# The loads of the first layer norm of a transformer layer: seven row buffers, constants on another queue, weights between the rows

### What does this kernel compute?

```python
def layernorm(x):
    m, v = jnp.mean(x, -1, keepdims=True), jnp.var(x, -1, keepdims=True)
    return (x - m) / jnp.sqrt(v + 1e-5)

def attn(h):                              # causal, 16 heads
    q, k, v = h @ w_q + b_q, h @ w_k + b_k, h @ w_v + b_v
    weights = softmax(mask(q @ k.T / sqrt(128)))
    return (weights @ v) @ w_o + b_o

def ffn(h):
    hidden = silu(h @ W1.T) * (h @ W3.T)
    return fwht(hidden) @ W2.T            # fwht: Walsh-Hadamard transform

x = x + attn(layernorm(x))
x = x + ffn(layernorm(x))
```

### What was edited?

The rows of x go alone on the sync queue, through seven buffers, and a buffer is loaded again when its row is normalized. The five constants are issued by ScalarE. The three weights of the first group are issued by GpSimd after rows 1, 3 and 5 have come, and the biases of v after them. The scaling of the q bias moves into step 2 of VectorE's loop, and ScalarE waits for it in step 7.

```diff
--- before.py
+++ after.py
@@ -183,7 +183,7 @@
 
         xlnT = view(8 * KB, BF16, NDC * T)
         xlnT3 = xlnT.rearrange("p (c t) -> p c t", c=NDC)
-        xrow = [view((72 + 8 * i) * KB, F32, D) for i in range(4)]
+        xrow = [view(o * KB, F32, D) for o in (72, 80, 88, 96, 180, 188, 196)]
         xln = [view(o * KB, BF16, D) for o in (140, 144, 152, 156)]
         xsq = [view((160 + 4 * i) * KB, BF16, D) for i in range(2)]
 
@@ -229,7 +229,7 @@
 
 
         s_const, s_bvb = sem("const"), sem("bvb")
-        s_x = [sem(f"x{i}") for i in range(4)]
+        s_x = [sem(f"x{i}") for i in range(7)]
         s_wq, s_wk, s_wv = sem("wq"), sem("wk"), sem("wv")
         s_wo = [sem(f"wo{i}") for i in range(4)]
         s_res, s_bob = sem("res"), sem("bob")
@@ -283,16 +283,11 @@
 
         @block.sync
         def _(e):
-            e.dma_start(out=identb[:, :], in_=idb_h[:, :]).then_inc(s_const, 16)
-            e.dma_start(out=h128_s[:, :], in_=h128_h[:, :]).then_inc(s_const, 16)
-            e.dma_start(out=bq_s[:, :], in_=bq_h[:, :]).then_inc(s_const, 16)
-            e.dma_start(out=bk_s[:, :], in_=bk_h[:, :]).then_inc(s_const, 16)
-            e.dma_start(out=mask_s[:, :], in_=mask_h[:, :]).then_inc(s_const, 16)
             for tc in range(NTC):
-                if tc >= 4:
-                    e.wait_ge(v_xlnT, tc - 3)
-                e.dma_start(out=xrow[tc % 4][:, :],
-                            in_=x_h[tc * 128:(tc + 1) * 128, :]).then_inc(s_x[tc % 4], 16)
+                if tc >= 7:
+                    e.wait_ge(v_xln, tc - 6)
+                e.dma_start(out=xrow[tc % 7][:, :],
+                            in_=x_h[tc * 128:(tc + 1) * 128, :]).then_inc(s_x[tc % 7], 16)
 
             e.wait_ge(t_proj, len(proj))
             for t in range(NQC):
@@ -329,10 +324,10 @@
 
         @block.gpsimd
         def _(e):
+            for tc, dst, src, s in ((1, w_s[0], wk_h, s_wk), (3, w_s[1], wq_h, s_wq), (5, w_s[2], wv_h, s_wv)):
+                e.wait_ge(s_x[tc], 16)
+                e.dma_start(out=dst[:, :], in_=src[0:128, :]).then_inc(s, 16)
             e.dma_start(out=bvb_s[:, :], in_=bvb_h[:, :]).then_inc(s_bvb, 16)
-            e.wait_ge(s_x[3], 16)
-            for dst, src, s in ((w_s[0], wk_h, s_wk), (w_s[1], wq_h, s_wq), (w_s[2], wv_h, s_wv)):
-                e.dma_start(out=dst[:, :], in_=src[0:128, :]).then_inc(s, 16)
             for g in range(1, NG):
 
                 for k, (src, s, n_before) in enumerate((
@@ -634,9 +629,6 @@
                 ins.then_inc(s_done, 1)
 
             e.memset(eps_col[:, :], EPS).then_inc(v_ones, 1)
-            e.wait_ge(s_const, 16 * 5)
-            e.tensor_scalar(out=bq_s[:, :], in0=bq_s[:, :], scalar1=SCALE, scalar2=None,
-                            op0=ALU.mult).then_inc(v_bq, 1)
 
             def add_v(it):
                 g, kind, tc, _ = proj[it]
@@ -653,10 +645,14 @@
             for s in range(23):
                 if s < NTC:
                     moments(s, a_stat, v_var)
+                if s == 2:
+                    e.wait_ge(s_const, 16 * 5)
+                    e.tensor_scalar(out=bq_s[:, :], in0=bq_s[:, :], scalar1=SCALE, scalar2=None,
+                                    op0=ALU.mult).then_inc(v_bq, 1)
                 if 1 <= s <= NTC:
                     if s >= 5:
                         e.wait_ge(t_xln, s - 4)
-                    apply(s - 1, a_sd, xrow[(s - 1) % 4][:, :], xln[(s - 1) % 4][:, :], v_xln)
+                    apply(s - 1, a_sd, xrow[(s - 1) % 7][:, :], xln[(s - 1) % 4][:, :], v_xln)
                 if 2 <= s <= NTC + 1:
                     e.wait_ge(t_xln, s - 1)
                     from_banks(xlnT3, s - 2, v_xlnT)
@@ -789,14 +785,20 @@
                                  func=AF.Identity, bias=bq_s[:, hc:hc + 1], scale=SCALE).then_inc(a_kq, 1)
 
 
+            e.dma_start(out=identb[:, :], in_=idb_h[:, :]).then_inc(s_const, 16)
+            e.dma_start(out=h128_s[:, :], in_=h128_h[:, :]).then_inc(s_const, 16)
+            e.dma_start(out=bq_s[:, :], in_=bq_h[:, :]).then_inc(s_const, 16)
+            e.dma_start(out=bk_s[:, :], in_=bk_h[:, :]).then_inc(s_const, 16)
+            e.dma_start(out=mask_s[:, :], in_=mask_h[:, :]).then_inc(s_const, 16)
             e.wait_ge(v_ones, 1)
-            e.wait_ge(v_bq, 1)
             for s in range(23):
                 if s < NTC:
-                    e.wait_ge(s_x[s % 4], 16 * (s // 4 + 1))
-                    sums(s, xrow[s % 4][:, :], xsq[s % 2][:, :], a_stat)
+                    e.wait_ge(s_x[s % 7], 16 * (s // 7 + 1))
+                    sums(s, xrow[s % 7][:, :], xsq[s % 2][:, :], a_stat)
                 if 1 <= s <= NTC:
                     root(s - 1, v_var, a_sd)
+                if s == 7:
+                    e.wait_ge(v_bq, 1)
                 if s >= 7:
                     evict_kq(2 * (s - 7))
                     evict_kq(2 * (s - 7) + 1)
```

### What did one profiled run look like?

One profiled execution on the slowest core, in us unless ns is written; L12 is line 12 of the kernel. 1 busy time (PEld: TensorE's weight loads), 2 busy tenths in 40 slices (PEclk: granted clock), 3 DMA queues, 4 the chain that ended last, 5 costly groups with the idle time before them and its releaser, 6 DMA issues.

```text
span 2495.9 us, 32945 instructions; the slowest of 8 cores (2478.2 to 2495.9 us)
## 1 busy us (share of the span) xinstructions
PE 2308.0 (92%) x12800; PEld 1200.8 (48%) x12800; DVE 900.0 (36%) x1522; ACT 495.2 (20%) x704; POOL 106.3 (4%) x145
## 2 busy tenths in 40 slices
PE   1799999999999858989999999999999979998998
PEld 1566565665665623434444444444444434443443
DVE  2435555555555662321214121731322184000000
ACT  4533323233233220321111111111111100000000
POOL 0000000000000033000000000000000000000000
PEclk9999999999999958999999999999999989999999
DMA  7322122121222266324344443443444574656421
GB/s 179 133 54 35 25 44 35 18 35 35 35 35 35 49 171 102 102 76 77 68 80 73 71 82 68 77 76 68 81 72 73 96 134 69 131 84 125 88 75 55
DMA packets 32981, 188.38 MB, mean 75 GB/s; under 512 B 4160, under 2 KB 4288, under 8 KB 12864
## 3 DMA queue, kind: packets, MB, share of 16 engines
q0 software_dynamic: 18000, 134.75, 32.2%
q1 hardware_dynamic: 14832, 51.53, 6.4%
HBM read 304.23 MB, written 16.78 MB: 129 GB/s over the span
## 4 chain that ended last, share of the span: by engine, by line
PE 84%; DMA 5%; DVE 5%; issue 3%; ACT 3%; DVEq 0%; SPq 0%; ACTq 0%
PE ps L573 36%; PE ps L416 21%; PE ps L601 14%; PE ps L487 3%; PE ps L468 3%; PE ps L454 3%; PE ps L526 2%; DMA out<-arena 2%; DMA arena<-x 2%; DMA arena<-x_spill 1%; ACT arena L768 1%; PE ps L557 1%; DVE arena L678 1%; DVE arena L735 1%; DVE arena L736 1%
## 5 line engine op out<-in xcount | busy, mean ns | idle before, releaser
L573 PE MATMUL ps<-arena 128*128 128x512 bf16 x4096 | 898.7, 380 | 7.5 <-DVE arena L711 5.3
L573 PEld LDWEIGHTS ps<-arena 128*128 128x128 bf16 x4096 | 401.5, 98 | 493.7 <-issue 13.4
L416 PE MATMUL ps<-arena 128*128 128x256 bf16 (+1 forms) x3648 | 609.1, 317 | 3.6 <-DVE arena L648 3.6
L601 PE MATMUL ps<-arena 128*128 128x512 bf16 x2048 | 455.7, 386 | 30.2 <-DVE arena L758 16.0
L416 PEld LDWEIGHTS ps<-arena 128*128 128x128 bf16 x3648 | 350.6, 98 | 166.6 <-issue 8.7
L601 PEld LDWEIGHTS ps<-arena 128*128 128x128 bf16 x2048 | 202.3, 99 | 283.5 <-issue 51.4
L743 DVE TENSOR_TENSOR arena<-arena,ps 128x512 bf16<-128x512 bf16 x128 | 87.9, 687 | 639.9 <-PE ps L573 639.9
L816 ACT ACTIVATE arena<-ps,arena 128x256 f32<-128x256 f32 (+7 forms) x128 | 156.3, 1221 | 426.7 <-DVE arena L687 426.7
L687 DVE TENSOR_REDUCE arena<-ps 128x1 f32<-128x256 f32 (+7 forms) x128 | 173.6, 1357 | 118.9 <-PE ps L456 118.2
L848 ACT ACTIVATE arena<-ps 128x512 bf16<-128x512 f32 x128 | 76.5, 597 | 564.9 <-PE ps L573 564.9
L758 DVE TENSOR_TENSOR arena<-arena,ps 128x512 f32<-128x512 f32 x32 | 22.0, 688 | 379.6 <-PE ps L601 303.3
(11 more groups left out here) (52 smaller groups left out, 787.8 us busy)
## 6 DMA issues: line engine op xcount, KB each, us to landing
arena<-w POOLq DMA_DIRECT2D x96, 1024.0 KB, 9.8
arena<-x SPq DMA_DIRECT2D x24, 1024.0 KB, 13.5
arena<-wk POOLq DMA_DIRECT2D x8, 1024.0 KB, 9.8
arena<-wq POOLq DMA_DIRECT2D x8, 1024.0 KB, 9.9
arena<-wv POOLq DMA_DIRECT2D x8, 1024.0 KB, 9.8
arena<-wo POOLq DMA_DIRECT2D x4, 2048.0 KB, 25.5
x_spill<-arena SPq DMA_DIRECT2D x8, 1024.0 KB, 4.1
arena<-x_spill SPq DMA_DIRECT2D x32, 256.0 KB, 5.9
```

The costliest lines, as they stand in the source:

```text
L416: ins = e.matmul(out, lhsT, rhs, start=(dc == 0), stop=(dc == NDC - 1))
L573: ins = e.matmul(pf(2 * (u % 2) + half)[:, :], w13_s[hb % 3][:, half * D + dc * 128:half * D + (dc + 1) * 128], xln2T3[:, dc, qb * 512:(qb ...
L601: ins = e.matmul(pf(t)[:, :], hid[loc[i]][:, t * 128:(t + 1) * 128], w2_s[m % 8][:, j * 512:(j + 1) * 512], start=(k == 0 and j == 0), sto ...
```

### How long did it take before?

| | before |
|---|---|
| time, median of 3 runs | 2498.5 us (2494.03 to 2500.37) |
| time of the profiled execution | 2497.49 us |
| its span, slowest core | 2495.9 us (cores: 2478.2 to 2495.9) |
| TensorE (PE) busy | 2308.0 us, 92% |
| VectorE (DVE) busy | 900.0 us, 36% |
| ScalarE (ACT) busy | 495.2 us, 20% |
| ends the chain of waits | PE 84%, DMA 5%, DVE 5%, issue 3%, ACT 3% |

### What was expected?

Up to the first score matmul, arriving rows of x, ScalarE's two passes per row and TensorE bound the kernel by turns. Saving 22 us before the projections and about 8 among them gave 30 us less: 2469 us, 2457 to 2483.

### Did it help?

New time over old: 0.9893, so faster.

The changed kernel takes 0.9893 of the time before (95% interval 0.9864 to 0.9921): 2471.44 and 2472.45 us against 2494.03 to 2501.98 us.

A forecast was written before the change was run, and what follows sets the result against it.

The forecast's parts named there:

- The time, 2469 us from 2457 to 2483: Whole kernel: 30 us less, 2469 us, within 2457 to 2483 us in 8 of 10 cases; faster by over 0.3%: 0.94.
- What this stage saves comes off the end whole: Up to the first score matmul at 172.32 us: nothing later is touched, so the saving should shorten the kernel in full.
- Rows 4 to 6 need no wait and fill the idle time of the transfers: Start of the kernel: these loads need no wait; before, ScalarE stood 14.82 us for row 4.
- The constants no longer stand ahead of x, so row 0 is there at 9 us: Start of the kernel: row 0 arrives at about 9 us (estimate); before, ScalarE started it at 16.12 us.
- The sixth transposes at 48 us, 22 us earlier: Where projections begin: ScalarE's pace gives 43 us, rows and weights to be moved make it 48, against 70.30 before.
- the 5 us put on for the transfers: Before the projections: 43 us raised to 48 because seven rows and two weights must by then have been moved.
- About 8 us among the projections: From projections to first score, 102 us before: later waits for x and some slow clock go, about 8 us.
- The constants land before they are used: Start of the kernel: constants trickling between 8 KB packets of x should arrive before use; no time cost was forecast.
- The other side: weights landing too late: First projections: wk, wq, wv each 15 us late, gain lost, 2513 us; slower by over 0.3% had chance 0.02.

### Why was the prediction right, and which steps of it were not?

The main cause of the gain is the number of row buffers. Before, the loads of the first four rows were nearly done at 20 us, the DMA engines were busy 20% of the next 5 us and 52% of the 5 us after, and row 4, asked for only once row 0's transposes were copied out (33.4 us), was not there before 48.84 us, behind three weights. The kernel before with nothing changed but seven buffers brought the first score matmul, with which attention begins, from 172.1 to 146.2 us and the time to 0.9896 [0.9873, 0.9918]; the whole change has 146.3 us and 0.9893. ("Sixth transposes" are those of row 5, after which the projections begin; their times and those of the first score are the middle of the undisturbed cores where they are given to a tenth of a us, and the slowest core's where to a hundredth.)

- *The time, 2469 us from 2457 to 2483.* Right: the two executions took 2471.44 and 2472.45 us; a gain of 30 us was forecast, 26 to 27 came.
- *What this stage saves comes off the end whole.* Right: from the first score to the end it is 2323.6 us before and 2323.8 after on the slowest core, and in the middle of the cores the first score and the end both come 25.8 us earlier.
- *Rows 4 to 6 need no wait and fill the idle time of the transfers.* Right in that their loads wait for no buffer, and this is the whole matter (ScalarE still stands for rows 4 and 5, as the next point tells): with four buffers put back into the changed kernel the first score went back to 165.6 us.
- *The constants no longer stand ahead of x, so row 0 is there at 9 us.* The 9 us were right (8.62), but the credit for it was wrong: the forecast counted 43 us to the sixth transposes from row 0's arrival and added 5 us for what must be moved. With row 0 at 8.62 us ScalarE stood 5.09 us for row 4 and 3.05 us for row 5, with the DMA engines busy all the time from 20 to 40 us; with the constants still ahead and seven buffers row 0 came at 14.78 us and ScalarE then did seven rows without a wait. The sixth transposes start at 50.9 us in the one and 48.2 in the other. The earlier row turned into waits for later rows.
- *The sixth transposes at 48 us, 22 us earlier.* It was 51.95 us, 18.35 us earlier; this is the term that was too large, by 3.65 us. ScalarE's pace alone would have given 43 us; the 5 us put on for the transfers were a guess that no row priced, and that 48 came this near is in part luck. ScalarE got row 5 at 39.72 us, and the chain behind it, two rows of sums and VectorE's order, takes 12.2 us to the transposes. The weights between the rows seem to be part of it: with them issued together after row 3, and the biases of v first, the transposes start at 48.4 us instead of 50.9 (47.9 to 50.5 and 49.3 to 53.2 over the cores).
- *About 8 us among the projections.* It was 7.84 us. ScalarE's waits for rows went from 28.9 us in all to 8.3, none of them after the first projection; two waits of TensorE of 4.33 us, behind ScalarE's evictions, stayed as forecast. The slow clock counts as well, as forecast: between the sixth transposes and the first score TensorE was idle 9.34 us instead of 13.54, and its work took 84.84 us at a mean granted clock of 0.96 instead of 88.48 us at 0.93.
- *The constants land before they are used.* Wrong: the mask took 28.3 us from its issue and held the first transposes until 32.24 us and VectorE for 9.07 us. The transposes need only the identity matrix, which had landed at about 9 us, but all five constants count on one semaphore and the kernel waits for the whole count. It cost nothing here, because row 5 set the pace: with the constants ahead of the rows the first transposes started at 23.48 us and the sixth at 51.84 us.
- *The other side: weights landing too late.* It didn't come. Each weight took 15.3 to 15.5 us, but the first, issued at 13.77 us, was in at 29 us, and the projections began at 53.60 us; the third, for v, was in at 55.4 us, and the first v item started at 72.38.

What stays open: on seven buffers an earlier release of the rows and the weights in one block are each worth about 2 us, which is near the spread between cores and launches and wasn't pursued.

### What carries over to other kernels?

Look for stretches at the start in which the transfers are idle while the consumer is about to starve; the loads that should fill them may be waiting for a buffer, as here, and three more buffers, in space that this kernel needs only from attention on, cost nothing here: the rest of the kernel took no longer. Moving an arrival earlier is worth something only up to the next bound: here ScalarE's 4.1 to 4.2 us a row from row 0's arrival and the busy transfers came to nearly the same moment, so the earlier row 0 and the spread weights bought nothing once the buffers were there. When a change has several parts, undo each from the new kernel and put each alone into the old one: here the constants and the weights in their new places brought the first score 6.5 us earlier with four buffers and nothing with seven.

### What did the runs show of the hardware that was not expected?

Here small loads issued on a second queue did not slip past a busy first one. Issued from ScalarE beside the queued rows, the five constants (8 to 64 KB) took 7.7, 11.8, 14.9, 20.1 and 28.3 us to land; on the sync queue ahead of the rows they took 1.9, 1.9, 2.0, 2.3 and 2.5 us (with the biases of v issued late, as in the changed kernel). The Trainium skill, "DMA: Bandwidth & Descriptors", section "Queues, rings and completion order", says that a DMA engine goes round between the queues it has work for, a packet at a time; the trace agrees in so far as the constants advance beside the rows but wait for a share of them, and no run here shows the single turns.

In the changed kernel a weight that moved beside rows of x took 15.3 to 15.5 us, against a median of 8.4 to 8.5 us for the same loads over the whole kernel.
